# Two-layer transformer on 8 cores: layer 1's residual kept in PSUM, its gate folded into the down weights on GpSimd

## The chip, the cores and the metric

The kernel runs on the 8 cores of one Trainium2 chip. Each core computes one of eight batch elements (256 tokens of 256 features); all cores run the same program and exchange nothing. The metric is the device time of the slowest core in microseconds (us). In what follows PE is TensorE, DVE is VectorE, ACT is ScalarE, POOL is GpSimd and SP is SyncE, as in the profile.

## The reference

Two layers, each an attention and a feed-forward block with adaptive layer norm. A vector per batch element is turned into shifts, scales and gates (`sa, ca, ga, sb, cb, gb`); a gate is pushed away from zero to a size of at least 0.25. Layer 0 has a plain attention and a mixture of 16 experts; layer 1, which the change is about, has a differential attention (two softmaxes, one subtracted from the other) and a gated feed-forward block:

```python
h = _layernorm(x) * (1 + ca) + sa
x = x + ga * _L1_attn_ref(h, ...)        # 16 heads, 2 softmaxes each, group norm, @ Wo
h = _layernorm(x) * (1 + cb) + sb
gate, up = split(h @ w_gate_up.T)        # 2 x 1024 columns
x = x + gb * ((silu(gate) * up) @ w_down.T)
```

`ga` and `gb` have one value for each of the 256 output features, so a gate can be multiplied either into a block's output or into the columns of its last weight matrix.

## The kernel before, in words

Every engine has its own instruction list, written out by hand, and engines meet through semaphores only. The program is a row of stages: norm and attention of layer 0, the experts, norm and attention of layer 1, norm and feed-forward of layer 1 (`ffn`), output.

**Weights of the feed-forward stages.** The 22 expert tiles and 8 `ffn` tiles are of one kind: 768 columns, of which 512 are the gate and up weights and the last 256 the down weights. A tile is loaded into one of 7 slots of `w_raw` (`weights_load`, L743), split into a rounded part `w_hi` (`weights_hi`, mostly ACT, L751) and the rest `w_lo` on POOL (`weights_lo`, L759), in 8 slots each. Four `ffn` tiles are split during the experts, one while layer 1's queries and keys are made, and three just ahead of attention 1.

**Attention 1** handles 24 chunks of probabilities, three to a set (`attention1_tensor`, `_scalar`, `_vector`, `_gpsimd`). For chunk m, PE makes scores with keys as rows (L1169, L1172), ACT takes their exponential (`exps`, L1286), and POOL cuts away what lies above the diagonal (`cut`, L1445); for a set of three cut chunks PE then makes the sums and the weighted values (`sums`, `values`, L1183). `sums(n)` waits for 3(n+1) cuts. Ahead of this, PE makes all scores a first time with queries as rows (`rows`, L1133 to L1141) for the row maxima, which DVE reduces (L1338, L1340), PE turns (L1149), ACT copies (L1279) and SP moves into place with 16 small DMAs (L1458). The first twelve of these `rows` run before chunk 0, with warm-up products (`keep_clock`, L106) between the first eight of them. POOL also multiplies the four parts of the output weights `wo` by the gate `ga` (L495), after chunks 6, 9, 12 and 15. At the end a group norm and the projection by `wo` (`project`, L1216) leave the attention's output in PSUM.

**Between attention 1 and ffn.** DVE adds that output to `x` in SBUF (`add_vector`, L473) and takes layer-norm statistics (L235, L239); ACT makes the reciprocal deviation (L253, L256); DVE normalises (L244); PE transposes (L264); ACT and DVE apply scale and shift (L271, L278) and split the result (L786, L792). PE meanwhile makes the shift and scale columns (L152), the product for `gb` (`gate_tensor`, L172) and warm-up products.

**ffn and the end.** PE runs the up products (L819) and down products (L873) back to back. DVE turns the gate product into `gb` between tiles 2 to 5 (`gate_vector`, L197 to L205), multiplies the two halves of the output by it (L484), adds `x` (L487), and SP writes the halves out (L1626).

Of the kernel before, what the change touches and what calls it, by code (L numbers as in the profile page):

```python
# [24 lines left out]
ALU = mybir.AluOpType  # L25
# [24 lines left out]
WT = 2 * KD * P + D  # L50
RAW_SLOTS = 7
W_SLOTS = 8
# [158 lines left out]
def norm_parts(sem, mods):  # L211
    shared = Parts()
    shared.counted, shared.moments_done, shared.logged, shared.rstd_done, shared.xn_done, shared.turned, h0, h1 = (
        sem(f"norm_{n}") for n in ("counted", "moments_done", "logged", "rstd_done", "xn_done", "turned",
                                   "h0_done", "h1_done"))
    every = []
    for i, mo in enumerate(mods):
        s = Parts()
        s.sems, s.i, s.mo, s.h_done, s.h_count = shared, i, mo, (h0, h1), i + 1
        every.append(s)  # L220
    return every
# [6 lines left out]

def norm_vector(v, c, s, wait_x, between=None):

    sems, i = s.sems, s.i
    for t in range(BT):
        wait_x(t)
        v.sem_inc(c.passed)
        v.bn_stats(c.stats[:, t, :], c.x[:, t, :]).then_inc(sems.counted, 1)  # L235
    for t in range(BT):
        v.wait_ge(sems.counted, BT * i + t + 1)
        v.sem_inc(c.passed)
        v.bn_aggr(c.moments[:, t, :], c.stats[:, t, :]).then_inc(sems.moments_done, 1)  # L239
    if between is not None:  # L240
        between()
    for t in range(BT):
        v.wait_ge(sems.rstd_done, BT * i + t + 1)
        v.tensor_scalar(c.xn[:, t, :], c.x[:, t, :], c.moments[:, t, 0:1], c.rstd[:, t:t + 1],  # L244
                        ALU.subtract, ALU.mult).then_inc(sems.xn_done, 1)
# [13 lines left out]
def norm_tensor(pe, c, s):  # L259

    for t in range(BT):
        pe.wait_ge(s.sems.xn_done, BT * s.i + t + 1)
        for half in range(KD):
            mm = pe.transpose(c.ps[:, 4 + half, t * P:(t + 1) * P], c.xn[:, t, half * P:(half + 1) * P], c.ident)  # L264
    mm.then_inc(s.sems.turned, 1)


def norm_scalar(a, c, s):
    a.wait_ge(s.mo.sems.mod_ready, 2 * (s.i + 1))
    a.wait_ge(s.sems.turned, s.i + 1)  # L270
    a.activation(c.h[:, 0, :], c.ps[:, 4, 0:T], ACT.Identity, scale=s.mo.scale[:, 0:1], bias=s.mo.shift[:, 0:1])\  # L271
        .then_inc(s.h_done[0], 1)


def norm_vector_h(v, c, s):
    v.wait_ge(s.mo.sems.mod_ready, 2 * (s.i + 1))
    v.wait_ge(s.sems.turned, s.i + 1)
    v.tensor_scalar(c.h[:, 1, :], c.ps[:, 5, 0:T], s.mo.scale[:, 1:2], s.mo.shift[:, 1:2], ALU.mult, ALU.add)\  # L278
        .then_inc(s.h_done[1], 1)
# [194 lines left out]


def add_gated_vector(v, c, m, mo):

    v.wait_ge(mo.sems.gate_ready, mo.i + 1)
    for t in range(BT):
        if t == 0:  # L480
            v.wait_ge(m.sems.first_done, m.i + 1)
        else:
            v.wait_ge(m.w.used, m.last + 1)
        v.tensor_tensor(c.gated[:, t, :], c.ps[:, y_bank(t), 0:D], mo.gate[:], ALU.mult).then_inc(m.sems.gated, 1)  # L484
# [373 lines left out]
def mlp_tensor_down(pe, c, m, n):  # L858
    w = m.w
    hi, lo = w.hi[n % W_SLOTS], w.lo[n % W_SLOTS]  # L860
    terms = ((c.act_hi, hi), (c.act_hi, lo), (c.act_lo, hi))

    order = [(t, e) for t in range(BT) for e in range(3)]
    if n >= m.last - 1:
        order = [(0, 0), (0, 1), (1, 0), (1, 1), (0, 2), (1, 2)]
        pe.wait_ge(m.sems.hi_done, n + 1)
    else:
        pe.wait_ge(m.sems.lo_done, n + 1)
    for t, e in order:
        a, b = terms[e]  # L870
        if n >= m.last - 1 and (t, e) == (0, 2):
            pe.wait_ge(m.sems.lo_done, n + 1)
        mm = pe.matmul(c.ps[:, y_bank(t), 0:D], a[:, n % 2, t * P:(t + 1) * P], b[:, 2 * KD * P:],  # L873
                       start=(n == m.first and e == 0), stop=(n == m.last and e == 2), skip_group_check=True)
        if n == m.last and (t, e) == (0, 2):
            mm.then_inc(m.sems.first_done, 1)
    mm.then_inc(w.used, 1)
# [59 lines left out]
def mlp_vector(v, c, m, mo, between=None):  # L937
    for n in m.tiles:
# [7 lines left out]
        if m.weigh and n < m.last:  # L946
            spread_weights(v, c, m, n + 1)
        if m.first + 2 <= n < m.first + 2 + GATE_STEPS:
            gate_vector(v, c, mo, n - m.first - 2)
# [168 lines left out]
def y1_bank(t):  # L1118

    return 4 + t  # L1120


def attention1_tensor(pe, c, q, o, next_mo):
# [63 lines left out]
    def sums(n):  # L1187
        pe.wait_ge(o.cut_done, 3 * (n + 1))

        wait_from_one(pe, o.scaled, n - 1)  # L1190
        weigh(n, sums_bank(n, SETS - 1), T, lambda kt: c.ones[:, :], o.sums_done)

# [62 lines left out]
    pe.wait_ge(o.scaled, SETS - 1)  # L1255
    keep_clock(pe, c, 2, 2)
    means(2)
# [12 lines left out]

def attention1_scalar(a, c, o):
    ps = c.ps
# [38 lines left out]
    for m in range(CHUNKS):  # L1311
# [122 lines left out]

def attention1_gpsimd(g_, c, o):
    def cut(m):
# [31 lines left out]
def program(nc, args):  # L1468
    with ExitStack() as stack:
# [58 lines left out]
        lam_step, gn_scaled = sem("lam_step"), sem("gn_scaled")  # L1528
        stack_cleared, out_done = sem("stack_cleared"), sem("out_done")
        c.fills = fills  # L1530

# [60 lines left out]
        def _(sp):  # L1592
# [30 lines left out]
            attention1_sync(sp, c, o1)  # L1623
            for t in range(BT):
                sp.wait_ge(ffn.sems.x_added, BT + t + 1)
                sp.dma_start(args.out[t * P:(t + 1) * P, :], c.x[:, t, :]).then_inc(out_done, 16)  # L1626
            sp.wait_ge(out_done, 16 * BT)

        @block.tensor
        def _(pe):  # L1630
# [33 lines left out]

            keep_clock(pe, c, 2, 4)
            norm_tensor(pe, c, norm1b)
            gate_tensor(pe, c, mo1b)
            keep_clock(pe, c, 2, 2)
            mlp_tensor(pe, c, ffn, None)

        @block.scalar
        def _(a):
# [45 lines left out]
            for t in range(LATE_SPLITS + 1, W_TILES):  # L1718
                weights_hi(a, w, t, True)
            attention1_scalar(a, c, o1)  # L1720

            norm_scalar_rstd(a, c, norm1b)
            norm_scalar(a, c, norm1b)
            mlp_scalar_split(a, c, ffn, norm1b)
            mlp_scalar_tile(a, c, ffn, ffn.first)
            for n in ffn.tiles:
                if n + 1 <= ffn.last:
                    mlp_scalar_tile(a, c, ffn, n + 1)
                mlp_scalar_hi(a, c, ffn, n)

        @block.gpsimd
        def _(g):
# [32 lines left out]
            for t in range(LATE_SPLITS + 1, W_TILES):  # L1765
                weights_lo(g, w, t)
            attention1_gpsimd(g, c, o1)

        @block.vector
        def _(v):  # L1770
# [51 lines left out]

            attention1_vector(v, c, o1, negate_lambda)
# [6 lines left out]
            mlp_vector(v, c, ffn, mo1b)  # L1830
            add_gated_vector(v, c, ffn, mo1b)

# [113 lines left out]
```

## Time and profile before

| what | value |
|---|---|
| median of 3 runs | 184.86 us (184.81 to 184.91) |
| the profiled execution: its own time | 185.03 us |
| the profiled execution: span of its slowest core | 183.2 us (cores 182.0 to 183.2) |
| share of the span in which PE is busy | 93% |
| the same for DVE, ACT, POOL | 70%, 58%, 48% |
| TensorE clock granted, of full speed | 0.995 to 1.000 on all cores |

A profile follows one execution on its slowest core. A row of the timeline gives a start from the span's beginning, a duration and what the engine had waited for. "x2" on a row means two instructions in a row whose work overlaps a little, so that the duration of the two is less than twice that of one. Engines' shares are averages over stages with different limits; what bounds a stage is read from that stage's waits.

### The profile page before, as it was taken

The page shows a single profiled execution, that of the slowest core. Times are in us where ns is not written, and L with a number is a line of the kernel's source. Part 1 is how long each engine was busy: PE and PEld are TensorE (multiplying, and loading weights), DVE is VectorE, ACT ScalarE, POOL GpSimd, SP SyncE. Part 2 cuts the span into 40 slices and gives each one's busy share as a digit, 9 for nine tenths or more (in the row PEclk, how much of TensorE's full clock was granted, in tenths as well). Part 3 has the DMA queues.
Part 4 walks back from the last instruction along what each step waited for, and adds up shares of the span by engine and source line. Part 5 has one row for each costly group of instructions (what it writes and reads, how often), then busy time and mean ns, then how long its engine had stood idle before and what let it go on. Part 6 is the DMA issues. An engine that isn't in the chain of part 4 may idle for free.

```text
span 183.2 us, 3901 instructions; the slowest of 8 cores (182.0 to 183.2 us)
## 1 busy us (share of the span) xinstructions
PE 170.3 (93%) x1359; PEld 135.1 (74%) x1359; DVE 127.7 (70%) x351; ACT 106.1 (58%) x231; POOL 88.7 (48%) x95
## 2 busy tenths in 40 slices
PE   7798999899899999999999999898999888999991
PEld 2355897546499999999999797564665555789991
DVE  5628796764779999777768888798554676645543
ACT  4316958594367676677775439717568872154340
POOL 8601899550008888888884066654455830000000
PEclk9999999999999999999999999999999999999999
DMA  4899985270002799989740000000000000000001
GB/s 115 210 304 311 314 285 178 88 263 0 0 0 82 177 293 214 316 236 301 192 124 4 0 2 0 0 1 6 1 4 1 4 0 2 4 2 0 4 0 57
DMA packets 9123, 18.74 MB, mean 102 GB/s; under 512 B 1392, under 2 KB 4240, under 8 KB 9104
## 3 DMA queue, kind: packets, MB, share of 16 engines
q1 hardware_dynamic: 8816, 18.15, 33.6%
q10 hardware_dynamic: 288, 0.34, 0.6%
q8 instruction: 11, 0.18, 0.4%
q14 instruction: 8, 0.07, 0.1%
HBM read 18.19 MB, written 0.26 MB: 101 GB/s over the span
## 4 chain that ended last, share of the span: by engine, by line
PE 73%; ACT 8%; DVE 7%; DMA 5%; issue 4%; SPq 1%; POOL 1%; DVEq 0%; ACTq 0%; POOLq 0%
PE ps L819 24%; PE ps L873 12%; PE ps L1183 6%; DMA wmod<-in_wmod 4%; PE ps L106 3%; PE ps L307 3%; PE ps L152 2%; PE ps L595 2%; PE ps L1172 2%; PE ps L608 2%; PE ps L549 2%; PE ps L583 2%; PE ps L1133 2%; PE ps L1216 2%; PE ps L433 2%
## 5 line engine op out<-in xcount | busy, mean ns | idle before, releaser
L759 POOL TENSOR_TENSOR w_lo<-w_raw,w_hi 128x768 fp32r<-128x768 f32 x30 | 55.5, 1852 | 29.1 <-ACT w_hi L751 21.5
L819 PE MATMUL ps<-q_rows,w_hi 128*128 128x256 f32 x240 | 44.5, 284 | 0.0
L819 PEld LDWEIGHTS ps<-q_rows,w_hi 128*128 128x128 f32 x240 | 37.4, 192 | 0.4 <-issue 0.4
L819 PE MATMUL ps<-q_rows,w_lo 128*128 128x256 f32 x120 | 33.7, 283 | 0.0
L873 PE MATMUL ps<-w_hi,q_rows 128*128 128x256 f32 x120 | 25.9, 286 | 0.0
L751 ACT ACTIVATE w_hi<-w_raw 128x768 fp32r<-128x768 f32 x24 | 20.1, 846 | 7.3 <-PE ps L873 7.3
L819 PEld LDWEIGHTS ps<-q_rows,w_lo 128*128 128x128 f32 x120 | 23.0, 192 | 0.0
L873 PEld LDWEIGHTS ps<-w_hi,q_rows 128*128 128x128 f32 x120 | 20.5, 191 | 0.2
L884 ACT ACTIVATE probs<-ps 128x256 f32<-128x256 f32 x30 | 11.5, 384 | 12.3 <-PE ps L819 12.3
L106 PE MATMUL ps<-warm 128*128 128x512 bf16 x53 | 17.1, 422 | 1.3 <-DVE warm L1771 1.3
L1445 POOL TENSOR_SCALAR_AFFINE_SELECT probs<-probs 128x256 f32<-128x256 f32 (+1 forms) x24 | 11.7, 490 | 13.3 <-ACT probs L1286 13.2
L1286 ACT ACTIVATE probs<-ps 128x512 f32<-128x512 f32 x24 | 13.7, 584 | 6.0 <-PE ps L1172 5.3
L903 DVE TENSOR_TENSOR probs<-probs,ps 128x256 f32<-128x256 f32 x30 | 12.4, 414 | 6.3 <-ACT probs L884 6.3
L873 PE MATMUL ps<-w_lo,q_rows 128*128 128x256 f32 x60 | 16.8, 283 | 0.0
L916 DVE TENSOR_TENSOR q_rows<-ps,q_rows 128x256 fp32r<-128x256 f32 x22 | 9.3, 422 | 5.5 <-ACT q_rows L897 5.3
L695 DVE TENSOR_REDUCE maxima<-ps 128x2 f32<-128x512 f32 x16 | 10.5, 688 | 2.3 <-PE ps L549 2.2
L1338 DVE TENSOR_REDUCE unit_maxima<-ps 128x2 f32<-128x512 f32 x16 | 10.4, 684 | 1.9 <-PE ps L1135 1.4
L873 PEld LDWEIGHTS ps<-w_lo,q_rows 128*128 128x128 f32 x60 | 11.5, 192 | 0.0
L307 PE MATMUL ps<-w_attn,h 128*128 128x256 f32 (+2 forms) x48 | 10.9, 383 | 0.3 <-ACT h L271 0.3
L665 ACT ACTIVATE probs<-ps 128x512 f32<-128x512 f32 x16 | 9.0, 594 | 3.3 <-PE ps L583 3.2
L307 PEld LDWEIGHTS ps<-w_attn,h 128*128 128x128 f32 x48 | 7.9, 190 | 3.6 <-issue 1.9
L908 DVE TENSOR_TENSOR ps<-probs,ps 128x256 f32<-128x256 f32 x22 | 9.4, 429 | 0.8
(175 smaller groups left out, 341.7 us busy)
## 6 DMA issues: line engine op xcount, KB each, us to landing
w_raw<-in_w_tiles SPq DMA_DIRECT2D x30, 384.0 KB, 5.0
wmod<-in_wmod SPq DMA_DIRECT2D x8, 256.0 KB, 5.5
w_attn<-in_w_attn SPq DMA_DIRECT2D x3, 512.0 KB, 8.2
wmod<-in_wmod SPq DMA_DIRECT2D x1, 1024.0 KB, 11.3
w_attn<-in_w_attn SPq DMA_DIRECT2D x1, 768.0 KB, 8.0
x_tokens<-in_x ACTq DMA_DIRECT2D x1, 256.0 KB, 3.1
w_attn<-in_w_attn SPq DMA_DIRECT2D x1, 256.0 KB, 8.3
q_rows<-max_rows SPq DMA_DIRECT2D x16, 2.0 KB
```

The lines of the kernel that those rows point to most:

```text
L106: pe.matmul(c.ps[:, bank, :], c.warm[:, 0:P], c.warm[:, :], start=True, stop=True)
L307: mm = pe.matmul(c.ps[:, bank, at:at + hi - lo], c.h[:, k, t * P:(t + 1) * P], c.w_qkv[:, k, lo:hi], start=(k == 0), stop=(k == KD - 1))
L695: v.tensor_reduce(c.maxima[h // PER_GROUP][:, :, h:h + 1], ps[:, row0_bank(h), :].rearrange("p (q k) -> p q k", q=BT), AX.X, ALU.max).then ...
L751: eng.activation(w.hi[t % W_SLOTS][:], w.raw[:, t % RAW_SLOTS, :], ACT.Copy).then_inc(w.hi_done, 1)
L759: g.tensor_tensor(w.lo[t % W_SLOTS][:], w.raw[:, t % RAW_SLOTS, :], w.hi[t % W_SLOTS][:].bitcast(F32), ALU.subtract)\
L819: mm = pe.matmul(c.ps[:, up_bank(n), part * T:(part + 1) * T], a[:, at:at + P], b[:, k, :], start=(first and e == 0), stop=(last and e == ...
L873: mm = pe.matmul(c.ps[:, y_bank(t), 0:D], a[:, n % 2, t * P:(t + 1) * P], b[:, 2 * KD * P:], start=(n == m.first and e == 0), stop=(n == m ...
L884: a.activation(c.silu[:, n % 2, :], c.ps[:, up_bank(n), 0:T], ACT.Silu).then_inc(m.sems.silu_done, 1)
L903: v.tensor_tensor(c.act[:, n % 2, :], c.silu[:, n % 2, :], c.ps[:, up_bank(n), T:2 * T], ALU.mult)\
L1183: mm = pe.matmul(ps[VT * j:VT * (j + 1), bank, at + first:at + T], of(kt), probs, start=(kt == 0), stop=(kt == 1), skip_group_check=True)
L1286: a.activation(c.probs[:, m % PROB_SLOTS, :], ps[:, key_bank(m), :], ACT.Exp, scale=SCALE).then_inc(o.exp_done, 1)
L1445: g_.affine_select(out=at, in_=at, compare_op=ALU.is_ge, fill=0.0, base=0, pattern=[[0, count], [1, P]], channel_multiplier=-1).then_inc(o ...
```

## The change

Layer 1 only. After the first part of the projection in attention 1, PE adds `x` into the same PSUM banks as a product with the identity matrix (`add_x_tensor`, two products in place of two warm-up products), so that the layer norm reads x plus attention straight from PSUM (banks 5 and 6). The `ffn` down products then accumulate onto these banks, and its result is the layer's output: DVE copies one half and ACT the other to SBUF, and SP and ACT each issue one output DMA. For this the down weights must hold the gate already. So PE makes the product for `gb` among the first `rows` of attention 1 (in place of two warm-up products), DVE makes `gb` between chunks 2 and 5, and the 256 down columns of all eight `ffn` tiles are treated apart from the other 512: POOL multiplies them by `gb` in place (`down_gate`), ACT rounds them (`down_hi`), and POOL takes the difference (`down_lo`), at given chunks of attention 1. As the raw down columns must live until then, `w_raw` has 8 slots.

```diff
-RAW_SLOTS = 7
+RAW_SLOTS = 8
...
+def add_x_tensor(pe, c, bank):
+
+    for t in range(BT):
+        pe.matmul(c.ps[:, bank(t), 0:D], c.ident, c.x[:, t, :], start=False, stop=False, skip_group_check=True)
...
+def down_gate(g, w, i, mo):
...
+    down = w.raw[:, t % RAW_SLOTS, DOWN]
+    g.tensor_tensor(down, down, mo.gate[:], ALU.mult).then_inc(w.down_gated, 1)
...
+def down_hi(a, w, i):
+    t = MOE_TILES + i
+    a.wait_ge(w.down_gated, i + 1)
+    a.activation(w.hi[t % W_SLOTS][:, DOWN], w.raw[:, t % RAW_SLOTS, DOWN], ACT.Copy).then_inc(w.down_hi, 1)
...
+def down_lo(g, w, i):
+    t = MOE_TILES + i
+    g.wait_ge(w.down_gated, i + 1)
+    g.wait_ge(w.down_hi, i + 1)
+    g.tensor_tensor(w.lo[t % W_SLOTS][:, DOWN], w.raw[:, t % RAW_SLOTS, DOWN], w.hi[t % W_SLOTS][:, DOWN].bitcast(F32),
+                    ALU.subtract).then_inc(w.down_lo, 1)
...
-LAMBDA_AT = 5
+LAMBDA_AT, GATE1_AT = 6, 2
+DOWN_GATE_AFTER = (7, 8, 13, 14, 18, 19, 22, 23)
+DOWN_HI_AFTER = (9, 10, 15, 16, 20, 21)
+DOWN_LO_AFTER = (10, 11, 16, 17, 20, 21)
...
-        if m < -4:
+        if m in (-10, -9):
+            gate_tensor(pe, c, next_mo, m + 10, m + 11)
+        elif m < -4:
             keep_clock(pe, c, 2, 1)
...
     pe.wait_ge(o.scaled, SETS - 1)
-    keep_clock(pe, c, 2, 2)
+    add_x_tensor(pe, c, y1_bank)
     means(2)
...
         if m in GATED_AFTER:
             gate_weights(g_, c, o, GATED_AFTER.index(m), o.mo)
+        if m in DOWN_GATE_AFTER:
+            down_gate(g_, w, DOWN_GATE_AFTER.index(m), next_mo)
+        if m in DOWN_LO_AFTER:
+            down_lo(g_, w, DOWN_LO_AFTER.index(m))
...
-            keep_clock(pe, c, 2, 4)
             norm_tensor(pe, c, norm1b)
-            gate_tensor(pe, c, mo1b)
-            keep_clock(pe, c, 2, 2)
+            keep_clock(pe, c, 2, 5)
             mlp_tensor(pe, c, ffn, None)
...
             norm_scalar_rstd(a, c, norm1b)
+            for i in range(len(DOWN_HI_AFTER), FFN_TILES):
+                down_hi(a, w, i)
             norm_scalar(a, c, norm1b)
...
+            a.wait_ge(w.used, W_TILES)
+            a.activation(c.x[:, 1, :], c.ps[:, y1_bank(1), 0:D], ACT.Copy).then_inc(x_final_act, 1)
+            a.wait_ge(x_final_act, 1)
+            a.dma_start(args.out[P:T, :], c.x[:, 1, :]).then_inc(out_done, 16)
...
-            add_vector(v, c, o1, lambda t: c.ps[:, y1_bank(t), 0:D])
-            norm_vector(v, c, norm1b, lambda t: v.wait_ge(o1.x_added, t + 1))
+            norm_vector(v, c, norm1b, lambda t: v.wait_ge(o1.y_done, t + 1), of=lambda t: c.ps[:, y1_bank(t), 0:D])
...
-            add_gated_vector(v, c, ffn, mo1b)
+            v.wait_ge(ffn.sems.first_done, ffn.i + 1)
+            v.tensor_copy(c.x[:, 0, :], c.ps[:, y1_bank(0), 0:D]).then_inc(x_final, 1)
```

**Place 1: POOL's list in attention 1.** Before, the stretch from chunk 15 to chunk 20 (`128x512` is the first chunk of a set, `128x2x128` the other two):

```order
L1445 AFFINE_SELECT probs<-probs 128x512
L495 TENSOR_TENSOR w_attn<-w_attn,gate1a 128x256
L1445 AFFINE_SELECT probs<-probs 128x2x128 x2
L1445 AFFINE_SELECT probs<-probs 128x512
L1445 AFFINE_SELECT probs<-probs 128x2x128 x2
```

With the change, the same six chunks (cuts at L1512, `wo` times `ga` at L511, `down_gate` at L779, `down_lo` at L792):

```order
L1512 AFFINE_SELECT probs<-probs 128x512
L511 TENSOR_TENSOR w_attn<-w_attn,gate1a 128x256
L1512 AFFINE_SELECT probs<-probs 128x2x128
L792 TENSOR_TENSOR w_lo0<-w_raw,w_hi0 128x256
L1512 AFFINE_SELECT probs<-probs 128x2x128
L792 TENSOR_TENSOR w_lo1<-w_raw,w_hi1 128x256
L1512 AFFINE_SELECT probs<-probs 128x512
L779 TENSOR_TENSOR w_raw<-w_raw,gate1b 128x256
L1512 AFFINE_SELECT probs<-probs 128x2x128
L779 TENSOR_TENSOR w_raw<-w_raw,gate1b 128x256
L1512 AFFINE_SELECT probs<-probs 128x2x128
L792 TENSOR_TENSOR w_lo2<-w_raw,w_hi2 128x256
```

Where two cuts followed each other, a two-input product or difference of 256 columns now stands between them; five of the twelve rows are new.

**Place 2: PE's list from the second projection to the first up product.** Before (L1199 are the group norm's averages):

```order
L1216 MATMUL ps<-w_attn,o 128x256 x2
L106 MATMUL ps<-warm 128x512 x2
L1199 MATMUL ps<-row_moments,consts_t 128x1
...
L1216 MATMUL ps<-w_attn,o 128x256 x5
L152 MATMUL ps<-cond_silu,wmod 128x64 x8
L106 MATMUL ps<-warm 128x512 x4
L264 MATMUL ps<-consts_t,ln_xn 128x128 x4
L172 MATMUL ps<-wmod,cond_wide 128x256 x2
L106 MATMUL ps<-warm 128x512 x2
L819 MATMUL ps<-q_rows,w_hi6 128x256
```

With the change:

```order
L1277 MATMUL ps<-w_attn,o 128x256 x2
L481 MATMUL ps<-x_tokens,consts_t 128x256 x2
L1260 MATMUL ps<-row_moments,consts_t 128x1
...
L1277 MATMUL ps<-w_attn,o 128x256 x5
L152 MATMUL ps<-cond_silu,wmod 128x64 x8
L266 MATMUL ps<-consts_t,ln_xn 128x128 x4
L106 MATMUL ps<-warm 128x512 x5
L872 MATMUL ps<-q_rows,w_hi6 128x256
```

The two products with the identity (L481) stand where two warm-up products stood; four warm-up products ahead of the transposes and the two products for `gb` behind them are gone.

## Rows read from the trace of the kernel before

**Rows 1.** The page's first line.
```profile
span 183.2 us, 3901 instructions; the slowest of 8 cores (182.0 to 183.2 us)
```
**Rows 2.** Chain of waits, attention 1, chunk 14 to `sums(4)`: start, us, what.
```profile
141.00 0.42 POOL probs L1445
...
141.46 1.51 PE ps L1183 x32
```
**Rows 3.** Timeline of POOL, chunks 12 to 23: start, us, instruction, idle before it.
```profile
139.00 0.63 POOL L1445 TENSOR_SCALAR_AFFINE_SELECT probs<-probs 128x512 f32<-128x512 f32 x1 [0.79 <-ACT probs L1286]
139.60 0.73 POOL L495 TENSOR_TENSOR w_attn<-w_attn,gate1a 128x256 f32<-128x256 f32 x1
140.29 0.41 POOL L1445 TENSOR_SCALAR_AFFINE_SELECT probs<-probs 128x256 f32<-128x256 f32 x1
...
148.42 0.89 POOL L1445 TENSOR_SCALAR_AFFINE_SELECT probs<-probs 128x256 f32<-128x256 f32 x2 [0.55 <-ACT probs L1286]
```
**Rows 4.** POOL's groups, 139 to 149.4: count | busy, mean ns | idle before.
```profile
L1445 POOL TENSOR_SCALAR_AFFINE_SELECT probs<-probs 128x256 f32<-128x256 f32 x8 | 3.4, 429 | 1.2 <-ACT probs L1286 1.0
L1445 POOL TENSOR_SCALAR_AFFINE_SELECT probs<-probs 128x512 f32<-128x512 f32 x4 | 2.5, 634 | 2.7 <-ACT probs L1286 2.7
L495 POOL TENSOR_TENSOR w_attn<-w_attn,gate1a 128x256 f32<-128x256 f32 x2 | 1.5, 731 | 0.0
```
**Rows 5.** POOL's groups over the whole span: differences of 768 and 256 columns.
```profile
L759 POOL TENSOR_TENSOR w_lo<-w_raw,w_hi 128x768 fp32r<-128x768 f32 x30 | 55.5, 1852 | 29.1 <-ACT w_hi L751 21.5 <-DVE h L278 7.0
L406 POOL TENSOR_TENSOR q_stack<-roped,q_stack 128x256 fp32r<-128x256 f32 x4 | 2.9, 734 | 0.1
```
**Rows 6.** Timeline of PE: the last `sums(7)`.
```profile
149.75 0.86 PE L1183 MATMUL ps<-probs,ones 128*32 128x256 f32 x16
```
**Rows 7.** Chain of waits, the first `rows` and what follows them.
```profile
117.29 0.22 PE ps L106
...
122.09 0.38 ACT max_rows L1279
...
124.71 0.50 PE ps L1172
```
**Rows 8.** A group of DVE, 116 to 161.
```profile
L1340 DVE TENSOR_REDUCE unit_maxima<-ps 128x4 f32<-128x512 f32 x8 | 5.5, 690 | 4.1 <-PE ps L1141 4.1
```
**Rows 9.** Windows, PE alone: stretch, its length, busy (count), granted clock, DMA share, GB/s.
```profile
149.00:153.60 4.60, 3.65 (x50) 1.00 0.00 2
```
**Rows 10.** Timeline of PE after the last set.
```profile
153.58 0.35 PE L1199 MATMUL ps<-row_moments,consts_t 128*128 128x1 f32 x2 [0.61 <-DVE row_moments L1368]
...
160.41 1.03 PE L172 MATMUL ps<-wmod,cond_wide 128*128 128x256 f32 x4
```
**Rows 11.** Timeline of DVE, the second norm of layer 1.
```profile
157.04 0.85 DVE L473 TENSOR_TENSOR x_tokens<-x_tokens,ps 128x256 f32<-128x256 f32 x2 [0.79 <-PE ps L1216]
157.81 0.75 DVE L235 BATCH_NORM_STATS2 ln_stats<-x_tokens 128x6 f32<-128x256 f32 x2
...
159.34 0.74 DVE L244 TENSOR_SCALAR ln_xn<-x_tokens,ln_moments,ln_rstd 128x256 f32<-128x256 f32 x2 [0.46 <-ACT ln_rstd L256]
...
160.69 0.54 DVE L278 TENSOR_SCALAR h<-ps,scale1b,shift1b 128x256 f32<-128x256 f32 x1 [0.48 <-PE ps L264]
```
**Rows 12.** Timeline of ACT, the same stretch.
```profile
160.67 0.56 ACT L271 ACTIVATE h<-ps,shift1b,scale1b 128x256 f32<-128x256 f32 x1 [1.22 <-PE ps L264]
161.27 0.42 ACT L786 ACTIVATE q_rows<-h 128x256 fp32r<-128x256 f32 x1
```
**Rows 13.** Timelines of PE, DVE and SP's queue at the end.
```profile
179.03 0.40 PE L873 MATMUL ps<-w_hi,q_rows 128*128 128x256 f32 x2
...
179.42 0.76 DVE L484 TENSOR_TENSOR probs<-ps,gate1b 128x256 f32<-128x256 f32 x2 [0.56 <-PE ps L873]
180.09 0.75 DVE L487 TENSOR_TENSOR x_tokens<-x_tokens,probs 128x256 f32<-128x256 f32 x2
180.53 0.83 SPq L1626 DMA_DIRECT2D out<-x_tokens  x2
```

More of the change, by code:

```diff
@@ L473, in add_vector, with take_x_scalar @@
         v.tensor_tensor(c.x[:, t, :], c.x[:, t, :], y(t), ALU.add).then_inc(o.x_added, 1)
+def add_x_tensor(pe, c, bank):
+    for t in range(BT):
+        pe.matmul(c.ps[:, bank(t), 0:D], c.ident, c.x[:, t, :], start=False, stop=False, skip_group_check=True)
+def take_x_scalar(a, c, o, norm, bank):
+    for t in range(BT):
+        a.wait_ge(o.y_done, t + 1)
+        a.wait_ge(norm.sems.xn_done, BT * norm.i + t + 1)
+        a.activation(c.x[:, t, :], c.ps[:, bank(t), 0:D], ACT.Copy).then_inc(o.x_added, 1)
 def add_gated_vector(v, c, m, mo):
@@ L736, in weights_parts @@
     w.hi_done, w.lo_done, w.used = (sem(f"w_{n}") for n in ("hi_done", "lo_done", "used"))
+    w.down_gated, w.down_hi, w.down_lo = (sem(f"w_down_{n}") for n in ("gated", "hi", "lo"))
     return w
@@ L863, in mlp_tensor_down @@
     order = [(t, e) for t in range(BT) for e in range(3)]
+    if not m.weigh:
+        pe.wait_ge(w.down_lo, n - m.first + 1)
     if n >= m.last - 1:
@@ L872, in mlp_tensor_down @@
             pe.wait_ge(m.sems.lo_done, n + 1)
-        mm = pe.matmul(c.ps[:, y_bank(t), 0:D], a[:, n % 2, t * P:(t + 1) * P], b[:, 2 * KD * P:],
-                       start=(n == m.first and e == 0), stop=(n == m.last and e == 2), skip_group_check=True)
+        mm = pe.matmul(c.ps[:, y_bank(m, t), 0:D], a[:, n % 2, t * P:(t + 1) * P], b[:, 2 * KD * P:],
+                       start=(m.weigh and n == m.first and e == 0), stop=(n == m.last and e == 2),
+                       skip_group_check=True)
         if n == m.last and (t, e) == (0, 2):
@@ L947, in mlp_vector @@
             spread_weights(v, c, m, n + 1)
-        if m.first + 2 <= n < m.first + 2 + GATE_STEPS:
+        if mo is not None and m.first + 2 <= n < m.first + 2 + GATE_STEPS:
             gate_vector(v, c, mo, n - m.first - 2)
@@ L1319, in attention1_scalar @@
             max_rows(turned_at(m))
+        if m in DOWN_HI_AFTER:
+            down_hi(a, w, DOWN_HI_AFTER.index(m))
         if m == RSTD0:
@@ L1452, in attention1_gpsimd @@
             gate_weights(g_, c, o, GATED_AFTER.index(m), o.mo)
+        if m in DOWN_GATE_AFTER:
+            down_gate(g_, w, DOWN_GATE_AFTER.index(m), next_mo)
+        if m in DOWN_LO_AFTER:
+            down_lo(g_, w, DOWN_LO_AFTER.index(m))
+    for i in range(len(DOWN_LO_AFTER), FFN_TILES):
+        down_lo(g_, w, i)
 def place_maxima(eng, c, o, p, half):
@@ L1623, in _ @@
             attention1_sync(sp, c, o1)
-            for t in range(BT):
-                sp.wait_ge(ffn.sems.x_added, BT + t + 1)
-                sp.dma_start(args.out[t * P:(t + 1) * P, :], c.x[:, t, :]).then_inc(out_done, 16)
+            sp.wait_ge(x_final, 1)
+            sp.dma_start(args.out[0:P, :], c.x[:, 0, :]).then_inc(out_done, 16)
             sp.wait_ge(out_done, 16 * BT)
```

58 lines of the change are left out of this document (38 added, 20 removed).

## The prediction

> **What bounds the kernel now.** I read the page first: the slowest core spans 183.2 us [rows 1], and the cores differ by little, so one core can be followed. Then I read the chain of waits, which runs mostly through PE; the question for each part of the change is therefore whether it takes work off PE's path, or lengthens the list of an engine that PE waits for. In attention 1 PE is not alone on the chain. One link matters: POOL's cut of chunk 14 ends at 141.42, and `sums(4)` starts on PE at 141.46 [rows 2]. Here PE waits for POOL. So I read POOL's timeline from there to its last cut [rows 3] and its groups in that stretch [rows 4]: it makes twelve cuts and two products of `wo` by the gate, and sits idle for 1.2 + 2.7 = 3.9 us in all, mostly waiting for ACT's exponentials. That idle time is all the room that new POOL work has. The last cut ends at 148.42 + 0.89 = 149.31, and `sums(7)` starts at 149.75 [rows 6], so it has 0.44 of slack, and no more. After `sums(7)` the rest is one thread: values, group norm, projection, norm, feed-forward. A late `sums(7)` moves everything behind it.
>
> **Part 1: POOL in attention 1.** The change gives POOL eight products and eight differences of 128x256. The same form of product takes 0.731 us [rows 4], the difference with the same output type 0.734 [rows 5]. A following instruction starts a little before the end of the last: a 512-column cut to the product behind it 139.60 - 139.00 = 0.60 (it lasts 0.63), product to cut 140.29 - 139.60 = 0.69 (it lasts 0.73) [rows 3]. The short cut lasts 0.41, and I take 0.37 from start to start by the same overlap. The four new instructions after chunks 7, 8, 10 and 11 I count at nothing: cut 12 itself still waited 0.79 for ACT [rows 3], more than one of them. Without that cover each would cost up to 0.69.
>
> From the start of cut 12 to that of cut 23 POOL must now pass, in order, four long cuts, seven short ones, two `wo` products and nine new instructions (products after chunks 13, 14, 18, 19 and 22, differences after 16, 17, 20 and 21): 4 x 0.60 + 7 x 0.37 + 11 x 0.69 = 12.58 us. No waiting is in this sum, so POOL can't be quicker unless cut 12 comes earlier. Cut 23 starts at 139.00 + 12.58 = 151.58, where it started at 149.31 - 0.41 = 148.90: 2.68 late. Less the slack of 0.44, **`sums(7)` is 2.25 us late**. A cruder count agrees: nine times 0.69 is 6.2, and the room is 3.9. The other seven of the sixteen are the four before cut 12 and three behind cut 23, which the feed-forward needs only some microseconds later. Who waits: ACT's `down_hi` stands between exponentials and waits for POOL's product, but the cuts are later still than those exponentials. Ends: the wide difference takes 1.852 for 768 columns [rows 5], 0.62 for 256; less the overlap that is 0.11 below 0.69, and nine of them make the delay 1.25. With no overlap at all between the 22 instructions, 0.03 to 0.04 each, it is 3.05.
>
> **Part 2: the first rows.** Two warm-up products of 0.22 [rows 7] become the two products for `gb`; the two of this kind now stand in the trace as four records in 1.03 [rows 10], about 0.43 each from start to start. That adds 2 x 0.21 = 0.42. The chain goes through PE alone up to the row maxima at 122.09, and from there to the scores at 124.71 [rows 7], so I take **+0.40**; the ends are 0 (if DVE's reductions pace this stretch instead) and 0.45. DVE's four steps for `gb` move here from the feed-forward, where they cost nothing either. I count them at nothing: one group of DVE's reductions alone waits 4.1 us for PE [rows 8]. Without that cover they would cost 4 x 0.42.
>
> **Part 3: x as a product.** Two products of 0.43 in place of two of 0.22: 0.42 more, ahead of an average for which PE waits 0.61 on DVE [rows 10]. It costs nothing, and 0.42 if the wait were gone. The later `sums(7)` moves both alike.
>
> **Part 4: the norm.** DVE's two additions go. The first statistics start at 157.04 in place of 157.81; the second need the projection's second half, which in the trace the second addition took at 157.04 + 0.85 - 0.42 = 157.47, where the second statistics started at 157.81 + 0.75 - 0.42 = 158.14 [rows 11]. That is 0.67 less. Against it the normalisation now reads PSUM: two of it take 0.74 from SBUF, and a like instruction from PSUM takes 0.54 in place of some 0.41 [rows 11], so 0.13 each at worst. PE has less to do there too: 4 x 0.22 + 1.03 + 2 x 0.22 become 5 x 0.22. The two late `down_hi`, some 0.42 each by the conversion of that width, fit into ACT's wait of 1.22 before `h` [rows 12]. I take **-0.60**, between -0.40 and -0.70.
>
> **Part 5: the end.** From PE's last product (179.03 + 0.40 = 179.43) to the end of the last addition (180.09 + 0.75 = 180.84) DVE works for 1.41 [rows 13]. What remains is one copy from PSUM on ACT, between 0.42 and 0.56 [rows 12], and a wait. With 0.42 and 0.04 that is **-0.95**, at best -1.00. The two halves then leave together, and not one behind the other: SP needed 0.83 for both issues [rows 13]. If they get in each other's way, up to 0.40 goes, which makes the other end -0.55; I stay near the better end because the copies themselves are certain.
>
> The Trainium skill speaks against that half of the gain ("DMA: Bandwidth & Descriptors", "Issuing engines are not separate DMA queues"): transfers started by different engines run on the same 16 DMA engines, and a second issuing engine only saves issue time, which is small. By that rule the end would give -0.55, and the sum below would be 0.40 higher; no row here shows two outputs at once.
>
> **The load of weights.** An eighth slot lets one tile of 384 KB come earlier. SP issues it behind the loads that attention 0 needs, so I count nothing. The narrower splits of the `ffn` tiles free POOL and ACT only where they waited already.
>
> **Sum**, against the profiled execution (185.03, which is its span of 183.2 and 1.83 around it): +0.40 + 2.25 - 0.60 - 0.95 = +1.10, or 186.13. It ran 0.17 above the median of the runs, so the forecast is **186.0 us**, 0.6% slower. All low ends together give 184.4 (0 + 1.25 - 0.70 - 1.00 = -0.45), all high ends 187.4 (0.45 + 3.05 - 0.40 - 0.55 = +2.55).
>
> **Rivals.**
> *A, POOL's work is hidden and the change is faster.* The mechanism is POOL's list alone. The delay is 2.25 less nine times what an added instruction costs below 0.69; it falls under the 1.15 that parts 2, 4 and 5 give at 0.57 an instruction, and to nothing at 0.44. Then 186.0 - 2.25 = 183.75. For it: POOL idles for half the span. Against it: the form was timed at 0.73 in this very stretch, and the idle time is cut into pieces by the waits for ACT.
> *B, no change that can be measured* (less than 0.2%, about 0.37 us, is what a measurement can tell here). The added instructions cost what the wide difference costs per column, 0.58: the delay is 1.25, and the time 185.0. Against it: a fixed cost per instruction is plain in 0.73 for a third of what takes 1.85.
> *C, the clock falls.* PE now stands still for some two microseconds more ahead of `sums(7)`. In the trace the granted clock stays at 1.00, the upper of its two levels (2.4 GHz), in a stretch where PE is busy for 3.65 of 4.60 [rows 9]; a longer wait is not shown. At 1.2 GHz the products of such a stretch would take 3.65 more: 189.6. The Trainium skill warns of this ("TensorE: Matmul & The Clock Gate", "HAM oscillation — how this bites in real kernels"): gaps in PE's work can bring the clock back to half. Here PE still has work on either side.
>
> **Chances.** The forecast 0.68, A 0.10, B 0.15, C 0.07. The range for 8 in 10 is the sum's own ends, 184.4 to 187.4: it holds the forecast and B, and leaves A and C out. Faster by over 0.2% comes from A and the lowest part of B and of the forecast, 0.13; within 0.2% from most of B and the lower part of the forecast, 0.16; slower is the rest, 0.71.
>
> **What would show it.** In POOL's rows: new products and differences of 0.73, no idle time from cut 12 on, cut 23 near 152 and `sums(7)` right behind it. On PE: waits for POOL's cuts before `sums(5)` to `sums(7)`; the score products after the first rows 0.4 later. The norm's statistics on PSUM, 0.6 less from projection to first up product; some 0.5 from last product to last issue. I am wrong on the main step if PE doesn't wait for cuts, if POOL still idles there, or if the new instructions take under 0.6; wrong on the size if `sums(7)` is under 1.3 or over 3.1 late.

## The result, and the profile after

The changed kernel takes **187.2 us** (median of 4 runs, 187.07 to 187.38), against 184.86 before: a ratio of 1.0121, 95% interval 1.0093 to 1.0149. It is 1.2% slower. The profiled execution ran 187.38, 2.35 above that of before. From the page of the changed kernel, the span and the chain's shares:

```profile
span 185.4 us, 3937 instructions; the slowest of 8 cores (184.4 to 185.4 us)
...
PE 65%; ACT 9%; DVE 9%; POOL 6%; issue 5%; DMA 4%; SPq 1%; ACTq 0%; DVEq 0%; POOLq 0%
```

POOL holds 6% of the chain, some 11 us, where it held 1% before. PE's timeline, the rows that waited, shows where it is waited for:

```profile
141.98 0.86 PE L1242 MATMUL ps<-probs,ones 128*32 128x256 f32 x16 [0.49 <-POOL probs L1512]
145.55 0.86 PE L1242 MATMUL ps<-probs,ones 128*32 128x256 f32 x16 [1.14 <-POOL probs L1512]
...
152.51 0.86 PE L1242 MATMUL ps<-probs,ones 128*32 128x256 f32 x16 [0.65 <-POOL probs L1512]
```

These are `sums(4)`, `sums(5)` and `sums(7)`; the last starts at 152.51, where it stood at 149.75 [rows 6]. POOL's groups from 139 to 153 have no idle time ahead of any (the last column), where the cuts had waited 3.9 us in all [rows 3, 4]:

```profile
L1512 POOL TENSOR_SCALAR_AFFINE_SELECT probs<-probs 128x256 f32<-128x256 f32 (+1 forms) x12 | 5.8, 481 | 0.0
L779 POOL TENSOR_TENSOR w_raw<-w_raw,gate1b 128x256 f32<-128x256 f32 x6 | 4.4, 726 | 0.0
L792 POOL TENSOR_TENSOR w_lo<-w_raw,w_hi 128x256 fp32r<-128x256 f32 x5 | 4.0, 806 | 0.0
L511 POOL TENSOR_TENSOR w_attn<-w_attn,gate1a 128x256 f32<-128x256 f32 x2 | 1.6, 818 | 0.0
```

The norm and the end, from DVE's timeline and that of all engines:

```profile
159.91 0.86 DVE L237 BATCH_NORM_STATS2 ln_stats<-ps 128x6 f32<-128x256 f32 x2 [0.90 <-PE ps L1277]
160.69 0.41 DVE L241 BATCH_NORM_AGGREGATE ln_moments<-ln_stats 128x2 f32<-128x6 f32 x2
161.55 0.99 DVE L246 TENSOR_SCALAR ln_xn<-ps,ln_moments,ln_rstd 128x256 f32<-128x256 f32 x2 [0.46 <-ACT ln_rstd L258]
...
181.57 0.40 PE L928 MATMUL ps<-w_hi,q_rows 128*128 128x256 f32 x2
181.89 0.42 DVE L1908 COPY x_tokens<-ps 128x256 f32<-128x256 f32 x1 [0.56 <-PE ps L928]
182.01 0.38 ACT L1804 ACTIVATE x_tokens<-ps 128x256 f32<-128x256 f32 x1 [1.13 <-PE ps L928]
182.34 0.37 SPq L1699 DMA_DIRECT2D out<-x_tokens  x1
182.42 0.36 ACTq L1806 DMA_DIRECT2D out<-x_tokens  x1
```

The two outputs, from the DMA view: the queues in the half microsecond from 183.5 (q1 is SP's, q10 ACT's; packets, MB, share of the 16 DMA engines), and the landings in us from issue:

```profile
q10 hardware_dynamic: 129, 0.12, 72.1%
q1 hardware_dynamic: 51, 0.04, 23.1%
...
out<-x_tokens SPq DMA_DIRECT2D x1, 128.0 KB, 2.1
out<-x_tokens ACTq DMA_DIRECT2D x1, 128.0 KB, 2.6
```

The share of the DMA engines that is busy, in tenths for 40 slices of half a microsecond, in the kernel before from 182.0 and in the changed one from 184.0:

```profile
DMA  7999999299949996992590370204022000000000
...
DMA  7204400400000000000000000000000000000000
```

The last packets of the outputs end at 182.43 and 184.14, which is 3.00 and 2.17 us after PE's last product (179.43 and 181.97).

Set against the profiled execution before, event by event, the 2.35 us are: -0.34 ahead of the first rows, which is not the change's (the two kernels of experiment 2, alike up to there, show +0.03 and -0.34); +0.44 in the first rows; +2.66 from there to `sums(7)`; 0 to the projection's end; -0.29 in the norm; +0.07 in the feed-forward; -0.26 from PE's last product to the end of the span (183.16 - 179.43 = 3.73 before, 185.44 - 181.97 = 3.47 now); +0.07 outside the span.

### The profile page after: what moved, and what is told of

It is laid out like the page before. It is cut to its first block, busy times and chain, and to the rows that moved or that the text cites. A ratio compares the mean times of both kernels' runs of the same rounds, so it can differ in the third digit from the quotient of the medians.

```text
span 185.4 us, 3937 instructions; the slowest of 8 cores (184.4 to 185.4 us)
## 1 busy us (share of the span) xinstructions
PE 170.2 (92%) x1358; PEld 135.6 (73%) x1358; DVE 130.4 (70%) x346; ACT 106.9 (58%) x240; POOL 95.2 (51%) x111
## 4 chain that ended last, share of the span: by engine, by line
PE 65%; ACT 9%; DVE 9%; POOL 6%; issue 5%; DMA 4%; SPq 1%; ACTq 0%; DVEq 0%; POOLq 0%
PE ps L872 23%; PE ps L928 12%; DMA wmod<-in_wmod 3%; PE ps L435 3%; POOL probs L1512 3%; PE ps L611 2%; PE ps L1242 2%; PE ps L624 2%; PE ps L309 2%; PE ps L106 2%; PE ps L152 2%; PE ps L565 2%; PE ps L599 2%; PE ps L266 2%; PE ps L1192 2%
## 5 line engine op out<-in xcount | busy, mean ns | idle before, releaser
L811 POOL TENSOR_TENSOR w_lo<-w_raw,w_hi 128x768 fp32r<-128x768 f32 (+1 forms) x30 | 50.8, 1695 | 30.8 <-ACT w_hi L802 30.1
L802 ACT ACTIVATE w_hi<-w_raw 128x768 fp32r<-128x768 f32 (+1 forms) x24 | 18.4, 774 | 7.3 <-PE ps L928 7.3
L106 PE MATMUL ps<-warm 128*128 128x512 bf16 x48 | 15.4, 427 | 1.3 <-DVE warm L1848 1.3
L1512 POOL TENSOR_SCALAR_AFFINE_SELECT probs<-probs 128x256 f32<-128x256 f32 (+1 forms) x24 | 11.5, 481 | 9.7 <-ACT probs L1349 9.4
L792 POOL TENSOR_TENSOR w_lo<-w_raw,w_hi 128x256 fp32r<-128x256 f32 x8 | 6.2, 777 | 9.0 <-ACT w_hi L785 9.0
```

The lines of the kernel that those rows point to most:

```text
L106: pe.matmul(c.ps[:, bank, :], c.warm[:, 0:P], c.warm[:, :], start=True, stop=True)
L802: eng.activation(w.hi[t % W_SLOTS][:, at], w.raw[:, t % RAW_SLOTS, at], ACT.Copy).then_inc(w.hi_done, 1)
L811: g.tensor_tensor(w.lo[t % W_SLOTS][:, at], w.raw[:, t % RAW_SLOTS, at], w.hi[t % W_SLOTS][:, at].bitcast(F32), ALU.subtract)\
L1512: g_.affine_select(out=at, in_=at, compare_op=ALU.is_ge, fill=0.0, base=0, pattern=[[0, count], [1, P]], channel_multiplier=-1).then_inc(o ...
```

## The experiments

The theory: POOL's longer list sets when PE may start `sums(7)`, and nothing else of the change costs as much. Rivals: ACT's new conversions stand between exponentials and wait for POOL's products (in the trace ACT waits 1.66 for one at 147.51), so that ACT is the cause; or the gate's products and DVE's steps are. The kernel before ran beside each on the same chip; ratios are to it.

**1. Without the gate on the down weights.** The part left out is the multiplication by the gate; the `ffn` tiles are split at full width again, and POOL's and ACT's instructions for the down columns go.

```diff
-    return slice(0, WT) if t < MOE_TILES else UP
+    return slice(0, WT)
...
-DOWN_GATE_AFTER = (7, 8, 13, 14, 18, 19, 22, 23)
-DOWN_HI_AFTER = (9, 10, 15, 16, 20, 21)
-DOWN_LO_AFTER = (10, 11, 16, 17, 20, 21)
+DOWN_GATE_AFTER = DOWN_HI_AFTER = DOWN_LO_AFTER = ()
...
```

> The changed kernel without the gate on the down weights (this part of the computation is left out): the feed-forward tiles are split at full width as before, POOL's eight products and eight differences and ACT's eight conversions go, all else stays. If the new work in attention 1 makes the delay, sums(7) comes back by the 2.66 us by which the trace has it late beyond the first rows, and the time falls from 187.2 to 184.5. If the later sums(7) comes from PE or DVE (the gate's products, DVE's four steps among the chunks), the time stays at 187.2.

Measured: 0.9983 (0.9969 to 0.9998), 0.31 us below before. The first rows still cost 0.44, from there to `sums(7)` nothing is lost (0.00), and the norm gives the same 0.29. The 2.66 us hang on this work on POOL and ACT.

**2. POOL's list alone, in the kernel before.** Fourteen products stand behind the chunks at which the change has its own products and differences; nobody waits for them.

```diff
+SPARE_AFTER = (7, 8, 10, 11, 13, 14, 16, 17, 18, 19, 20, 21, 22, 23)
...
+        if m in SPARE_AFTER:
+            i = SPARE_AFTER.index(m)
+            wait_from_one(g_, c.spare_done, i - 1)
+            g_.tensor_tensor(c.spare[i % 2][:], o.mo.gate[:], o.mo.gate[:], ALU.mult).then_inc(c.spare_done, 1)
```

> The kernel before, with fourteen products of 128x256 added on POOL behind the same chunks; nobody waits for them and nothing reads them. If POOL's occupied time is the whole price, sums(7) is late by 2.2 to 2.7 us and the time is 187.1 to 187.5. If the price comes from ACT, whose conversions in the changed kernel stand between exponentials and wait for POOL, the time stays near 184.9.

Measured: 1.0090 (1.0074 to 1.0106), and `sums(7)` 1.57 late: well above ACT's rival, short of mine. POOL's groups from 139 to 153 say why; this product has one tile for both sources and is shorter:

```profile
L1457 POOL TENSOR_TENSOR spare<-gate1a 128x256 f32<-128x256 f32 x11 | 7.1, 644 | 0.0
```

Most of them lasted 0.61 us. So the run was made again with two different tiles (`c.consts[:, 0:D]` as the first).

> The kernel with POOL's list alone once more, the fourteen products now with two different tiles as sources, as in the changed kernel; with one tile as both sources they lasted 0.61 us and sums(7) was 1.59 late. If the length of POOL's list is the whole price, a product lasts 0.73, nine of them add 9 x 0.12 = 1.1 us, sums(7) is 2.65 late and the time is 187.5. If the changed kernel owes the last microsecond to ACT's conversions, sums(7) stays 1.6 late and the time is 186.7.

Measured: 1.0134 (1.0090 to 1.0178); from the first rows on `sums(7)` loses 2.72. The same view, and PE's row:

```profile
L1457 POOL TENSOR_TENSOR spare<-consts_t,gate1a 128x256 f32<-128x256 f32 x10 | 7.3, 728 | 0.0
...
152.13 0.86 PE L1184 MATMUL ps<-probs,ones 128*32 128x256 f32 x16 [1.25 <-POOL probs L1446]
```

The length of POOL's list alone makes the whole delay, with nobody waiting for its results. ACT's rival falls: its wait of 1.66 is a consequence.

**3. Both outputs issued by SP**, in the changed kernel: on the profiled core the end gave 0.26 where 0.95 was forecast, and the transfer that ACT issues landed 2.6 us after its issue.

```diff
             sp.dma_start(args.out[0:P, :], c.x[:, 0, :]).then_inc(out_done, 16)
+            sp.wait_ge(x_final_act, 1)
+            sp.dma_start(args.out[P:T, :], c.x[:, 1, :]).then_inc(out_done, 16)
...
-            a.wait_ge(x_final_act, 1)
-            a.dma_start(args.out[P:T, :], c.x[:, 1, :]).then_inc(out_done, 16)
```

> The changed kernel with both output transfers issued by SP; ACT still copies the second half. If the transfer that ACT issues lands late because of its queue (2.6 us from issue to landing, where the second one of SP took 1.8 before), the second landing comes 1.8 after an issue 0.4 later than ACT's, so 0.4 earlier than now: 186.8 us. If the two transfers share the same 16 engines and it does not matter who issues, the time stays within 0.2 of 187.2, or is up to 0.3 longer for the second issue behind the first.

Measured: 1.0142 (1.0111 to 1.0174); no gain. From PE's last product to the end of the span, as a mean over the 8 cores, the kernel before needs 3.85, the changed one 3.17 and this one 3.33. My theory of a slow ACT queue fell.

The times of the packets split these means. The last packet ends 2.99 us after PE's last product before, 2.16 with the change and 2.25 here, on every core within 0.05 of each other. So with the change the data are through 0.83 earlier, where the last issue is 1.06 earlier (0.45 after the last product, not 1.51). I put the difference of 0.23 down to the outputs' meeting: in the half microsecond from 183.5 the rows above have the 16 DMA engines busy for 72.1% with one queue and 23.1% with the other. Who issues matters little: here the last issue is 0.32 later than in the change and the last packet 0.09. From the last packet to the landing it takes another 0.47, 0.60 and 0.68 in the mean, and 0.4 from there to the end of the span. The time to the landing differs from core to core in the same kernel, 0.34 to 0.71 before and 0.34 to 0.90 in the change; the two profiled cores happen to have 0.34 and 0.90. What sets it is open.

**4. The new work moved behind the last cut**, but for four products, and PE's products for `gb` ahead of the first rows. ACT's conversions stand behind the group norm's last two reciprocals.

```diff
-DOWN_GATE_AFTER = (7, 8, 13, 14, 18, 19, 22, 23)
-DOWN_HI_AFTER = (9, 10, 15, 16, 20, 21)
-DOWN_LO_AFTER = (10, 11, 16, 17, 20, 21)
+DOWN_GATE_AFTER = (7, 8, 10, 11, 23)
+DOWN_HI_AFTER = DOWN_LO_AFTER = ()
...
+    gate_tensor(pe, c, next_mo)
     wait_rows(pe, q, len(q.plan))
...
-        if m in (-10, -9):
-            gate_tensor(pe, c, next_mo, m + 10, m + 11)
...
```

> The changed kernel with two things moved: the two products for the gate stand ahead of the first rows, where PE waits 0.88 us for DVE, and not among them; on POOL four products stand after chunks 7, 8, 10 and 11 and all else behind the last cut, ACT's conversions after the second group of group norm. If the prices are PE's in the first rows (0.43) and POOL's list (2.66), both go, and the time is 187.2 - 3.1 = 184.1. If the first rows do not gain, 184.5; if the conversions or the late products now hold back the group norm or the first down product, 185 or more. The normalisation from PSUM lasts 0.99 for two now; if that is PSUM's price it stays, and if it is ACT's and POOL's work beside it, it falls to about 0.75 and the time by 0.2 more.

Measured: 1.0121 (1.0108 to 1.0134), no better than the change. Yet both prices were gone: first rows and `sums(7)` lie within 0.05 of before. Then the projection's end is 3.0 us late, with the granted clock at 1.00 from 149 to 161. Its DVE and POOL rows:

```profile
149.38 1.32 DVE L1463 SCALAR_TENSOR_TENSOR gn_bias<-gn_minus_mean,gn_scale,gn_wb 128x1 f32<-128x1 f32 x2
150.61 0.90 DVE L1469 TENSOR_SCALAR o<-q_stack,gn_scale,gn_bias 128x256 f32<-128x256 f32 x1
...
149.26 2.84 POOL L779 TENSOR_TENSOR w_raw<-w_raw,gate1b 128x256 f32<-128x256 f32 x4
153.54 5.55 POOL L792 TENSOR_TENSOR w_lo<-w_raw,w_hi 128x256 fp32r<-128x256 f32 x8 [1.44 <-ACT w_hi L785]
```

The two small DVE instructions take 1.32 instead of 0.35, and the affine of 256 columns 0.90 instead of 0.41 (the rows of experiment 7 show both undisturbed). DVE's group norm, on which PE waits, is slow while POOL works. That was the third way to lose the time, and the prediction's rivals did not have it. To tell it from ACT's conversions:

**5. Twelve idle products behind the last cut of the kernel before**, which nobody waits for.

```diff
+SPARES = 12
...
+    for i in range(SPARES):
+        wait_from_one(g_, c.spare_done, i - 1)
+        g_.tensor_tensor(c.spare[i % 2][:], c.consts[:, 0:D], o.mo.gate[:], ALU.mult).then_inc(c.spare_done, 1)
```

> The kernel before, with twelve products of 128x256 on POOL behind its last cut, which nobody waits for and nothing reads. If POOL's reads of SBUF hold DVE back (DVE's small instructions of group norm took 0.6 to 1.3 us beside POOL's products where they take 0.2), the projection ends some 2 to 3 us later and the time is 187 to 188. If the delay in the run with the list behind the cuts came from ACT's conversions or from waits for POOL's results, nothing changes: 184.9 to 185.1.

Measured: 1.0128 (1.0072 to 1.0185). The same DVE rows, beside POOL's:

```profile
149.18 1.31 DVE L1396 SCALAR_TENSOR_TENSOR gn_bias<-gn_minus_mean,gn_scale,gn_wb 128x1 f32<-128x1 f32 x2
150.41 0.90 DVE L1402 TENSOR_SCALAR o<-q_stack,gn_scale,gn_bias 128x256 f32<-128x256 f32 x1
...
149.06 8.57 POOL L1456 TENSOR_TENSOR spare<-consts_t,gate1a 128x256 f32<-128x256 f32 x12
```

POOL's work alone slows DVE. Its price is smaller than this core shows: from `sums(7)` to the projection's end it loses 3.43 us, but its clock fell there too (last section). On the six cores whose clock stayed at 1.00 the loss is 2.33, and that is POOL's part. The one execution in which every core kept 0.995 or more took 187.05, 1.8 above the kernel before. Experiment 4, with no fall of the clock, lost 3.0 because its POOL work reaches further, to 159.09: the group norm's last two DVE instructions lasted 0.65 and 0.78 there, 0.22 and 0.41 here.

The Trainium skill states this ("SBUF — State Buffer", "Who interferes with whom"): GpSimd and VectorE share one pair of SBUF ports, which a DVE instruction with two SBUF inputs, or in a two-port mode, can't have while GpSimd holds it; DVE instructions with at most one SBUF input outside those modes don't contend. The traces agree: the slowed ones read SBUF only; `gn_stats`, with one input from SBUF, lasts 0.43 beside POOL's products (at 153.74 in this run) as it does without them; and `ln_xn`, which reads PSUM, lasts 0.99 in the changed kernel, where POOL works beside its second half, and 1.00 in experiment 1, where POOL is idle.

**6. The work moved to where POOL idles and DVE reads PSUM**: seven products ahead of the first cut, six differences behind cuts 4 to 11. PE's products for `gb` stand ahead of the first rows, as in experiment 4.

```diff
...
+LAMBDA_AT, GATE1_AT = 6, 1
+DOWN_GATE_AFTER = (-1,) * 7 + (0,)
+DOWN_HI_AFTER = (0, 0, 4, 4, 4, 4)
+DOWN_LO_AFTER = (4, 4, 7, 8, 10, 11)
...
     for r in range(ROWS_AHEAD1):
         max_of(r)
+        if GATE1_AT <= r < GATE1_AT + GATE_STEPS:
+            gate_vector(v, c, next_mo, r - GATE1_AT)
...
```

> The changed kernel with its new work moved to where POOL idles and DVE reads PSUM: the gate's two products ahead of the first rows, DVE's four steps for the gate between the first row maxima, seven of POOL's products ahead of the first cut and one behind it, six differences behind cuts 4, 7, 8, 10 and 11, the last two differences where they are. If the prices were the first rows (0.43), POOL's list (2.66) and, behind the cuts, POOL against DVE, all three go; the norm's gain of 0.28 and the end's of 0.3 to 0.8 stay, and the kernel is 0.6 to 1.1 us faster than before: 184.0 to 184.5. If seven products do not fit ahead of the first cut, or DVE's steps hold up the row maxima, the row products or cut 0 come late by as much, up to 0.7, and it is level with before.

Measured: 0.9998 (0.9976 to 1.0020). `sums(7)` and the projection's end lose 0.7, no more, and all of it between the first row maxima. There DVE has next to no free time, and a step for the gate adds about 0.33 from start to start:

```profile
118.53 0.42 DVE L199 TENSOR_SCALAR gate_size<-ps 128x256 f32<-128x256 f32 x1
118.87 0.68 DVE L1403 TENSOR_REDUCE unit_maxima<-ps 128x2 f32<-128x512 f32 x1
119.46 0.41 DVE L202 TENSOR_TENSOR gate_size<-gate_size,ps 128x256 f32<-128x256 f32 x1
```

The wait of 4.1 in [rows 8] lies later, ahead of three reductions at 130.04, 133.77 and 137.50. In the change the steps stand around the first of these waits, and cost nothing. POOL's products, from 120.89 to 125.73 here, slow none of the reductions beside them (0.69, as in [rows 8]).

**7. Products in POOL's gaps, differences behind the splits of `h`.** DVE's steps go to chunks 0 to 3, the eight products into gaps where cuts waited for ACT, the differences to a stretch in which DVE's group norm is done. PE's products for `gb` and ACT's conversions stand much as in experiment 4.

```diff
+LAMBDA_AT, GATE1_AT = 6, 0
+DOWN_GATE_AFTER = (4, 4, 5, 7, 8, 10, 11, 20)
+DOWN_HI_AFTER = DOWN_LO_AFTER = ()
...
             attention1_gpsimd(g, c, o1, w, mo1b)
+            g.wait_ge(ffn.sems.h_lo_done, KD * (ffn.i + 1))
+            for i in range(FFN_TILES):
+                down_lo(g, w, i)
```

> The changed kernel with its new work moved once more: the gate's two products ahead of the first rows, DVE's four steps for the gate behind the row maxima of chunks 0 to 3 (they held up the first row maxima by 0.7 us where they stood between those), POOL's eight products behind cuts 4 (two), 5, 7, 8, 10, 11 and 20, where it waited for exponentials before, ACT's conversions behind the group norm's reciprocals, and all eight differences behind DVE's splits of h, so that POOL reads nothing while DVE does the group norm. If the prices are the first rows, POOL's list, POOL beside DVE, and the DVE's steps in the first row maxima, none is left: sums(7) and the projection's end come within 0.2 us of where the kernel before has them, the norm gives 0.28 and the end 0.3 to 0.8, and the time is 0.6 to 1.0 us below that of before. If the differences now hold back DVE in the first feed-forward tiles, the first down product comes late and it is level or slower.

Measured: 0.9969 (0.9957 to 0.9982), 0.6 us faster than before. One product still hurt, the one behind cut 20 (the projection's end 0.21 later). With it as a third behind cut 4:

> The last version with one thing moved: POOL's eighth product stands behind cut 4, as a third there, and not behind cut 20, where it made the values of the seventh set 0.48 us late and the projection's end 0.21. POOL waited 0.21 us ahead of cut 5 behind two products, so a third makes cut 5 late by about 0.5. If the second set's sums have that much room, the projection's end comes 0.2 us earlier and the time is 0.1 to 0.2 us below that of the last version, 0.7 us below before. If not, cut 5 passes its 0.5 on and nothing is won, or 0.2 is lost.

Measured: 0.9954 (0.9938 to 0.9969), some 0.8 us faster than the kernel before. It beats both kernels. POOL's and DVE's rows:

```profile
128.51 2.11 POOL L779 TENSOR_TENSOR w_raw<-w_raw,gate1b 128x256 f32<-128x256 f32 x3
130.57 0.40 POOL L1515 TENSOR_SCALAR_AFFINE_SELECT probs<-probs 128x256 f32<-128x256 f32 x1
...
161.93 5.98 POOL L792 TENSOR_TENSOR w_lo<-w_raw,w_hi 128x256 fp32r<-128x256 f32 x8 [12.85 <-DVE q_rows L848]
...
149.18 0.35 DVE L1463 SCALAR_TENSOR_TENSOR gn_bias<-gn_minus_mean,gn_scale,gn_wb 128x1 f32<-128x1 f32 x2
149.45 0.41 DVE L1469 TENSOR_SCALAR o<-q_stack,gn_scale,gn_bias 128x256 f32<-128x256 f32 x1
```

Cut 5 is 0.46 late by three products ahead of it and has caught up at cut 9; `sums(2)` to `sums(7)` start as in the kernel before. The norm gives 0.29 here too, and the end 0.78 (3.85 to 3.07, mean over the cores).

## Why the prediction was right in sign and low in size

The forecast was 186.0 with 184.4 to 187.4 around it; the time is 187.2, near the upper end. The direction and the main mechanism held, and the size was half of what it should have been. Against the profiled execution the sum was +1.10 and the trace has +2.35; term by term:

- **Part 2, first rows, +0.40.** 0.44 in the trace, and none of it in experiment 4, where the two products stand in PE's wait ahead of the first rows. DVE's steps cost nothing at chunks 2 to 5, as counted; "nothing" did not hold in the first rows (experiment 6).
- **Part 1, POOL's list, +2.25.** The mechanism held: no idle time, cuts late, and PE waiting for them at `sums(5)` and `sums(7)` as said, and at `sums(4)`; ahead of `sums(6)` it waits 0.89 for DVE's spread instead. The size is 2.66. From cut 12's start to cut 23's the walk said 12.58 and the trace has 12.89:

```profile
138.27 0.94 POOL L792 TENSOR_TENSOR w_lo<-w_raw,w_hi 128x256 fp32r<-128x256 f32 x1
139.17 0.63 POOL L1512 TENSOR_SCALAR_AFFINE_SELECT probs<-probs 128x512 f32<-128x512 f32 x1
...
143.18 0.90 POOL L511 TENSOR_TENSOR w_attn<-w_attn,gate1a 128x256 f32<-128x256 f32 x1
...
150.15 0.90 POOL L792 TENSOR_TENSOR w_lo<-w_raw,w_hi 128x256 fp32r<-128x256 f32 x1
152.06 0.40 POOL L1512 TENSOR_SCALAR_AFFINE_SELECT probs<-probs 128x256 f32<-128x256 f32 x1
```

  Two instructions in that stretch lasted 0.90 instead of 0.73, which is 0.34 more. A third, 0.94 at 138.27, is one of the four that I counted at nothing, and made cut 12 itself 0.08 late. Each of the three overlaps a DVE instruction with two inputs from SBUF (`q_stack<-q_stack` at 142.85, 149.60 and 138.21). The walk took each instruction's time as its own; beside DVE it isn't.
- **Part 3, x as a product, 0.** `sums(7)` and the projection's end are both 2.75 late.
- **Part 4, the norm, -0.60: mis-sized.** It gives 0.29, in experiments 1 and 7 too. The statistics do start 0.66 earlier against the projection's end (157.81 to 159.91 is 2.10 later, the end 2.75). But reading PSUM costs 0.11 there (0.86 against 0.75 [rows 11]) and 0.25 in the normalisation (0.99 against 0.74). I had seen 0.13 each "at worst" for the two normalisations, and booked 0.07 for both; for the statistics I had booked nothing.
- **Part 5, the end, -0.95: this step failed.** The copies saved what was said: PE's last product to the last issue shrank from 1.51 to 0.45. But the last issue to the end of the span grew from 2.22 to 3.02 on the profiled cores. I gave the outputs' meeting at most 0.40, and put it at nothing "because the copies themselves are certain". By the packets it is 0.23: from the last issue to the last packet 1.72 now, 1.49 before. With the -0.55 of the other end the sum would have been nearer. What the Trainium skill states ("DMA: Bandwidth & Descriptors", "Issuing engines are not separate DMA queues") agrees with the trace: the transfers that the two engines issue share the DMA engines. The other 0.56 lies between the last packet and the landing, which the prediction has no term for and no run explains. Most of it belongs to the two profiled cores alone: as a mean over the cores the end gave 0.68, on the profiled ones 0.26.
- **The rivals.** A and B are out: an instruction on POOL costs 0.69 and more from start to start, not 0.57. C is out for this change: the granted clock stays at 1.00 from 141 to 155, with PE busy for 10.32 of 14.

Parts 4 and 5 make 0.31 + 0.69 of the 1.25 that the sum missed, part 1 another 0.41; 0.42 of the 0.69 is the bad luck of the profiled core, and its start, 0.34 early, is luck the other way.

## What to carry to other kernels

Walk the list of an engine that others wait for, instruction by instruction, before giving it more: free time counts only where it lies, between one release and the next. When work moves, ask what the neighbour on its port does in the new place, and whether that is on the path: POOL's new work cost 2.7 us among the cuts and 3.0 behind them beside the group norm; with the products in gaps between early cuts and the differences behind the group norm, nothing was lost up to the projection's end. A gain at the end counts only when the data have landed, not when they are issued.

## What the runs showed of the hardware that was not expected

- POOL beside DVE slows both: a POOL product or difference from 0.73 to 0.90 and 0.94, DVE's smallest two-input instructions from 0.35 for two to 1.32.
- A POOL product of a tile with itself lasts 0.61, of two tiles 0.73.
- From the last packet of an output to its landing it took 0.34 to 0.90 us, differing from core to core in every kernel measured here, the one before included.
- In experiment 5 the clock fell on two of the eight cores, 2 and 3, after PE's waits had grown. The windows of core 2, its slowest (after the length the busy times of PE, PE's weight loads, DVE, ACT and POOL, then the granted clock, a mean over the window, DMA share, GB/s):

```profile
153.00:157.00 4.00, 2.59 (x12) 1.28 (x11) 3.07 (x11) 0.46 (x2) 4.00 (x7) 0.98 0.00 0
157.00:161.00 4.00, 3.89 (x14) 3.24 (x14) 2.03 (x6) 0.00 (x0) 0.63 (x1) 0.59 0.02 4
```

  Core 3, with PE busy for 2.73 in the first window, fell to 0.64 in the second; cores 0, 1 and 4, busy for 2.69, 2.61 and 2.72, kept 1.00. What decided between them is open. The fall cost 1.1 us: the loss to the projection's end is 3.4 on cores 2 and 3, and 2.33 on the others. Rival C's mechanism exists, if not in the change.
